# The first lane's value on TensorE, and one score sum over four lanes, in a scan of attention-like combinations

**Profiler page.** How to read it: one execution, slowest core, us unless ns; L and a number is a source line. 1 busy time by engine, 2 the same in 40 slices (tenths; PEclk the granted TensorE clock), 3 DMA queues, 4 the chain that set the end, 5 groups by cost and what they waited for, 6 DMA issues and landing times. The chain is left out here.

```text
span 847.1 us, 12216 instructions
## 1 busy us (share of the span) xinstructions
PE 692.7 (82%) x3930; PEld 519.9 (61%) x3930; DVE 607.6 (72%) x889; ACT 281.6 (33%) x746; POOL 656.3 (77%) x524
## 2 busy tenths in 40 slices
PE   6769998989888988888888777667768979999790
PEld 4558766646555655555555555434435979999790
DVE  5667699999999998998997589997887460000303
ACT  3332322222222322222225641112213556656360
POOL 6799589998888988988987584789880667777751
PEclk9889999999899998998998979799988989999896
DMA  9920010110110110110210000121114348787864
GB/s 275 184 68 26 26 51 25 50 50 26 50 51 26 50 50 26 50 50 26 50 38 14 26 26 27 38 72 48 49 40 117 99 142 225 203 236 229 270 189 158
DMA packets 56516, 73.15 MB, mean 86 GB/s; under 512 B 7156, under 2 KB 32804, under 8 KB 56456
## 3 DMA queue, kind: packets, MB, share of 16 engines
q1 hardware_dynamic: 50728, 62.76, 27.2%
q0 software_dynamic: 4544, 9.38, 3.1%
q10 hardware_dynamic: 1184, 0.24, 0.1%
HBM read 34.72 MB, written 16.66 MB: 61 GB/s over the span
## 5 line engine op out<-in xcount | busy, mean ns | idle before, releaser
L1146 PE MATMUL ps_h<-terms,eye 128*128 128x512 f32 x480 | 248.8, 674 | 71.8 <-DVE terms L1524 71.8
L693 POOL TENSOR_TENSOR prod<-left,keys 128x768 f32<-128x768 f32 x124 | 222.5, 1817 | 7.7 <-POOL keys L661 4.7
L1146 PEld LDWEIGHTS ps_h<-terms,eye 128*128 128x128 f32 x480 | 98.6, 216 | 195.3 <-issue 183.6
L959 ACT ACTIVATE z_sq<-ps_h 128x512 f32<-128x512 f32 x80 | 47.7, 597 | 279.1 <-PE ps_h L1146 279.1
L1524 DVE TENSOR_TENSOR terms<-att,ps_v 128x1024 f32<-128x1024 f32 x120 | 139.0, 1213 | 0.4
L702 POOL TENSOR_TENSOR q_sb<-left,z 128x512 f32<-128x512 f32 x60 | 74.8, 1270 | 50.0 <-DVE z L1500 50.0
L1457 DVE TENSOR_REDUCE score<-prod 128x48 f32<-128x1536 f32 x62 | 105.7, 1744 | 2.3 <-POOL prod L693 2.3
L1691 DVE TENSOR_TENSOR v_sb<-v_sb,q_sb 128x1024 f32<-128x1024 f32 x4 | 4.9, 1237 | 136.7 <-DMA q_sb<-back_y 136.7
L747 POOL DMA_INDIRECT back_y<-prod,back_row x78 | 77.7, 996 | 31.3 <-issue 18.9
L1157 PEld LDWEIGHTS ps_v<-w_scan,both_t 128*128 128x128 f32 x640 | 79.8, 198 | 33.0 <-issue 23.2
L1157 PE MATMUL ps_v<-w_scan,both_t 128*128 128x128 f32 x640 | 82.0, 283 | 18.1 <-ACT both_t L892 15.7
(11 more groups left out here) (231 smaller groups left out, 1010.5 us busy)
## 6 DMA issues: line engine op xcount, KB each, us to landing
w_now<-in_L_ffn_w_dram SPq DMA_DIRECT2D x78, 256.0 KB
left<-q_sb SPq DMA_DIRECT2D x36, 224.0 KB
prod<-sorted_h SPq DMA_DIRECT2D x18, 260.0 KB, 3.5
sorted_h<-terms SPq DMA_DIRECT2D x2, 1300.0 KB, 21.7
sorted_h<-terms SPq DMA_DIRECT2D x2, 1235.0 KB, 19.5
x_sb<-in_L_attn_x_dram SPq DMA_DIRECT2D x4, 512.0 KB, 6.5
v_sb<-back_y SPq DMA_DIRECT2D x4, 512.0 KB, 4.6
q_sb<-back_y SPq DMA_DIRECT2D x4, 512.0 KB, 5.9
```

What stands on the lines that cost most here:

```text
L693: tt(prod[:, n % 2, :, l], l4[:, :, l:l + 1, :].to_broadcast([P, J, KEYS, HD]), keys[:], ALU.mult).then_inc(pool_prod, 1)
L1146: last = nc.tensor.matmul(ps_h[:, half], eye[:], terms[:, half * J // 2:(half + 1) * J // 2, :, m], start=(m == 0), stop=(m == KEYS - 1))
```

**Old kernel.**

| what | value |
|---|---|
| median of 3 runs | 849.62 us (848.31 to 850.2) |
| profiled execution: its own time, its span | 849.19 us, 847.1 us |
| granted TensorE clock, mean | 0.918 |
| TensorE busy | 692.7 us (82%) |
| VectorE busy | 607.6 us (72%) |
| GpSimd busy | 656.3 us (77%) |
| ScalarE busy | 281.6 us (33%) |
| products of both_t with the scan's weight, L1157, x640 | 82.0 us |
| sums of terms in PSUM, L1146, x480 | 248.8 us |

**Computes.**

```python
def _combine(left, right, W):
    q = left.reshape(B, T, LANES, hd)
    k = right.reshape(B, T, LANES, hd)
    v = ((left + right) @ W).reshape(B, T, LANES, hd)
    scores = jnp.einsum('btld,btmd->btlm', q, k) * hd ** (-0.5)
    att = jax.nn.softmax(scores, axis=-1)
    z = jnp.einsum('btlm,btmd->btld', att, v)
    denom = (1.0 + jnp.arange(LANES, dtype=z.dtype))[None, None, :, None]
    z = _rms_norm(z) / denom
    return left + z.reshape(B, T, C)

def _pscan2(x, W, identity):
    d = 1
    while d < T:                       # 10 levels
        ident = jnp.broadcast_to(identity, (B, d, C))
        shifted = jnp.concatenate([ident, x[:, :-d]], axis=1)
        x = _combine(shifted, x, W)
        d *= 2
    return x
```

**Modification.** Three things. The first lane of v is no longer a column block of the product that VectorE reads: TensorE adds it straight into ps_h, with eight matmuls a stage of both_t by a weight that holds the first lane four times (add_first), and VectorE's addition of it to the last terms goes. Since both_t is now read twice, it gets two buffers, and ScalarE adds the scan's identity element to its first rows while it copies (bias), where a small matmul did that before. In early stages one reduction over all four lanes replaces two reductions over two lanes each; it waits for the last lane's product.

```diff
     def sums_until(n):
-        return sum(3 if waits_for_neighbour(m) else 2 for m in range(n + 1))
+        return sum(3 if waits_for_neighbour(m) else 1 for m in range(n + 1))
...
-        both_t = sb("both_t", [P, J * P])
+        both_t = sb("both_t", [P, 2, J * P])
...
             def both_out(n):
-                if n >= 1:
-                    act.wait_ge(v_full, v_use[order[n - 1]] + 1)
-                evacuate(both_t, order[n])
+                d = 1 << order[n][1]
+                rows = max(d // J, 1)
+                if n >= 2:
+                    act.wait_ge(first_added, n - 1)
...
+                for half in range(2):
+                    first, last = half * J // 2, (half + 1) * J // 2
+                    new = slice(first, max(first, min(d, last)))
+                    old = slice(new.stop, last)
+                    act.wait_ge(t_full, t_use[order[n]] + half + 1)
+                    if new.stop > first:
+                        out = nc.scalar.activation(into[:, new, 0:rows], summed_t[:, new, 0:rows], ACT.Identity,
+                                                   bias=ident_col[:])
+                        out = nc.scalar.activation(into[:, new, rows:], summed_t[:, new, rows:], ACT.Copy)
+                    if last > old.start:
+                        out = nc.scalar.activation(into[:, old], summed_t[:, old], ACT.Copy)
+                    out.then_inc(t_free, 1)
...
-                    if new:
-                        at = ps_t[:].rearrange("p (j t) -> p j t", j=J)[:, new[0]:new[-1] + 1, 0:first_rows]
-                        last = nc.tensor.matmul(at, ident_row[0:1, :], ones[0:1, 0:1].to_broadcast([1, len(new) * first_rows]),
-                                                start=False, stop=True)
...
+            def add_first(n):
+
+                if n == 0:
+                    pe.wait_ge(w_first_ready, 1)
                 if n >= 1:
                     pe.wait_ge(own_scaled, n)
+                for j in range(J):
+                    half, at = divmod(j, J // 2)
+                    last = nc.tensor.matmul(ps_h[:, half, at * C:(at + 1) * C], both_t[:, n % 2, j * P:(j + 1) * P],
+                                            w_first[:], start=at == 0, stop=False)
+                last.then_inc(first_added, 1)
...
-                                                start=(m == 0), stop=(m == KEYS - 1))
+                                                start=False, stop=(m == KEYS - 1))
...
-                    last = nc.tensor.matmul(ps_v[:, j * width:(j + 1) * width], src_t[:, j * P:(j + 1) * P], rhs,
-                                            start=True, stop=True)
+                    last = nc.tensor.matmul(ps_v[:, j * C:j * C + KEYS * HD], both_t[:, n % 2, j * P:(j + 1) * P],
+                                            w_scan[:, HD:], start=True, stop=True)
...
             for n in range(STAGES):
-                products(both_t, w_scan[:], order[n], C, order[n])
+                differences_of_v(n)
...
                     both_transposed(n + 1)
+                add_first(n)
                 add_terms(n)
...
-            def sum_products(n, lanes):
-
-                dve.wait_ge(pool_prod, LANES * n + lanes.stop)
-                nc.vector.tensor_reduce(score[:, n % 2, :, lanes, 1:], prod[:, n % 2, :, lanes], AX,
-                                        ALU.add).then_inc(summed, 1)
+            def sum_products(n):
+
+                dve.wait_ge(pool_prod, LANES * (n + 1))
+                nc.vector.tensor_reduce(score[:, n % 2, :, :, 1:], prod[:, n % 2], AX, ALU.add).then_inc(summed, 1)
...
                 for m in range(KEYS):
-                    last = tt(terms[:, :, :, m], att[:, s, :, :, m:m + 1].to_broadcast([P, J, LANES, HD]),
-                              v4[:, :, 1 + m:2 + m].to_broadcast([P, J, LANES, HD]), ALU.mult)
-                    if m < KEYS - 1:
-                        last.then_inc(terms_ready, 1)
-                after(step(last))
-                tt(terms[:, :, :, 2], terms[:, :, :, 2], v4[:, :, 0:1].to_broadcast([P, J, LANES, HD]),
-                   ALU.add).then_inc(v_free, 1)
+                    tt(terms[:, :, :, m], att[:, s, :, :, m:m + 1].to_broadcast([P, J, LANES, HD]),
+                       v4[:, :, m:m + 1].to_broadcast([P, J, LANES, HD]),
+                       ALU.mult).then_inc(terms_ready if m < KEYS - 1 else v_free, 1)
...
                 elif n < STAGES:
-                    sum_products(n, slice(0, 2))
-                    sum_products(n, slice(2, LANES))
+                    sum_products(n)
                     soften(n)
```

More of the change, by code:

```diff
@@ L116, in adaln_block @@
         w_scan = sb("w_scan", [P, P])
+        w_first = sb("w_first", [P, P])
+        ident_col = sb("ident_col", [P, 1])
         gate = sb("gate", [P, E])
@@ L253, in adaln_block @@
         next_done, next_copied, next_t_copied = sem("next_done"), sem("next_copied"), sem("next_t_copied")
-        norm_sum, norm_total, norm_ready, w_scan_ready = (
-            sem("norm_sum"), sem("norm_total"), sem("norm_ready"), sem("w_scan_ready"))
+        norm_sum, norm_total, norm_ready, w_scan_ready, w_first_ready = (
+            sem("norm_sum"), sem("norm_total"), sem("norm_ready"), sem("w_scan_ready"), sem("w_first_ready"))
         t_full, t_free, v_full, v_free = sem("t_full"), sem("t_free"), sem("v_full"), sem("v_free")
@@ L277, in adaln_block @@
             sem("keys_ready"), sem("pool_prod"), sem("summed"), sem("terms_ready"))
-        shifted_ready, expo_ready, z_full, zsq_ready = (
-            sem("shifted_ready"), sem("expo_ready"), sem("z_full"), sem("zsq_ready"))
+        shifted_ready, expo_ready, z_full, zsq_ready, first_added = (
+            sem("shifted_ready"), sem("expo_ready"), sem("z_full"), sem("zsq_ready"), sem("first_added"))
         arg_ready, guess_ready, root_ready, own_scaled, half_ready, state_ready = (
@@ L554, in weights @@
                              w1[bass.ds(e, 1)].rearrange("a c f -> c (a f)")).then_inc(w1_in[g % WEIGHT_BUFFERS], 16)
-            sp.wait_ge(ident_in, 16)
+            sp.wait_ge(ident_in, 32)
             def load(q):
@@ L866, in _ @@
                           .to_broadcast([P // 2, C])).then_inc(ident_in, 16)
+            act.dma_start(ident_col[:], identity.rearrange("(c a) -> c a", a=1),
+                          allow_slow_non_contiguous=True).then_inc(ident_in, 16)
             nc.scalar.preload_act_table_set("natural_log_exp_and_others")
@@ L962, in both_out @@
             def both_out(n):
-                if n >= 1:
-                    act.wait_ge(v_full, v_use[order[n - 1]] + 1)
-                evacuate(both_t, order[n])
+                d = 1 << order[n][1]
[3 more added lines that the diff above has]
+                if n == 0:
+                    act.wait_ge(ident_in, 32)
+                into = both_t[:, n % 2].rearrange("p (j t) -> p j t", j=J)
+                summed_t = ps_t[:].rearrange("p (j t) -> p j t", j=J)
+                for half in range(2):
[10 more added lines that the diff above has]
+                    out.then_inc(t_free, 1)
             def h_t_free(use):
@@ L1115, in both_transposed @@
                 pe.wait_ge(shifts_ready, 1 + SHIFTS)
-                pe.wait_ge(ident_in, 16)
                 for half in range(2):
                     slots = range(half * J // 2, (half + 1) * J // 2)
-                    new = [j for j in slots if j < d]
                     for j in slots:
@@ L1123, in both_transposed @@
                             last = nc.tensor.matmul(into, q_sb[:, b, j], eye_and[:, level - 3], start=j == slots[0],
-                                                    stop=False)
+                                                    stop=j == slots[-1])
                         else:
@@ L1127, in both_transposed, with add_terms @@
                             last = nc.tensor.matmul(into, q_sb[:, b, (j - d) % J], eye[:] if j >= d else wrap[:],
-                                                    start=False, stop=j == slots[-1] and not new)
-                    first_rows = max(d // J, 1)
-                    if new:
-                        at = ps_t[:].rearrange("p (j t) -> p j t", j=J)[:, new[0]:new[-1] + 1, 0:first_rows]
-                        last = nc.tensor.matmul(at, ident_row[0:1, :], ones[0:1, 0:1].to_broadcast([1, len(new) * first_rows]),
-                                                start=False, stop=True)
+                                                    start=False, stop=j == slots[-1])
                     last.then_inc(t_full, 1)
-            def add_terms(n):
+            def add_first(n):
+                if n == 0:
+                    pe.wait_ge(w_first_ready, 1)
                 if n >= 1:
                     pe.wait_ge(own_scaled, n)
+                for j in range(J):
[3 more added lines that the diff above has]
+                last.then_inc(first_added, 1)
+            def add_terms(n):
                 for m in range(KEYS):
```

(22 more changed lines are left out.)

**Estimate beforehand.** The prediction took a loop between VectorE and GpSimd to bound the early stages. From 849.6 us, +32 for early stages and -6 for late ones, experts untouched, gave 876 us, range 863 to 888.

**After the run.** Run time went up by 4.2%.

The changed kernel took 885.25 us (median; 884.54 to 886.47) against 849.69 us (848.31 to 850.2) for the kernel before beside it: ratio 1.0423, 95% interval 1.0404 to 1.0441, so 35.6 us slower.

What follows compares the result with a forecast made beforehand.

Steps and rivals of the forecast that it cites:

- The price of a stage: Early stages, after the change: 6.03 + 3.40 + 4.53 = 14.0 us; some 27 of 31 pay 1.2 us each, +32 us.
- small steps: VectorE in early stages, from the maximum of the scores to the released addition on GpSimd: 4.53 us.
- The addition taken from VectorE lies outside the loop: Early stages: removing VectorE's 1.22 us addition to the last terms saves nothing; VectorE idles about 2.5 us a stage.
- What bounded the kernel before: Early stages before: a VectorE-GpSimd loop, not VectorE's load alone, 6.03 + 1.7 + 4.53 = 12.3 us.
- TensorE's added matmuls fit in: TensorE's eight added matmuls, about 2 us a stage, fit into the longer early stage.
- The late stages' gain of 6 us: Nine late stages: addition gone, clock perhaps kept up for the sum of terms; 0 to 1.7 us each, -6 us.
- The strongest way to the other side: Early stages: GpSimd's products early enough, loop not binding, VectorE's 1.2 us a stage saved until GpSimd limits; near 820 us.

**Why the prediction was right.**

The main cause of the loss is the single sum over four lanes. With that alone the kernel took 883.7 us, 34.4 us more than before; with the rest of the change alone it took 841.57 us, 7.7 us less; with both 885.25 us. So the rest of the change gains something only where the two sums are kept. VectorE cannot begin the joined sum until GpSimd has multiplied the last lane, and GpSimd cannot multiply the last two lanes until it has added z of the stage before, which VectorE gives it. So the whole sum, 3.35 us, comes into that round trip, where 1.75 us of it stood when the first half could run beside GpSimd. The loop takes 13.96 us a stage, against 12.38 us with the two sums put back. When the two sums were kept and only the first one's start was moved behind the last lane, the kernel took 887.59 us (one run), so it is the wait that costs, not the long instruction.

- **The price of a stage.** Forecast: 6.03 us on GpSimd, 3.40 us of sum, 4.53 us of small steps, together 14.0 us, 1.2 us above before. Measured 13.96 us, and 32.0 us more over the early stages where 27 stages of 1.2 us, 32 us, were forecast. Right in mechanism and size for the kernel after.
- **The addition taken from VectorE lies outside the loop.** Right. With the one sum and the addition both there, VectorE waited 1.47 us a stage for the last product; with the addition gone it waited 2.73 us, the 1.22 us longer. VectorE's busy time fell by 48.5 us over the program and none of it showed.
- **What bounded the kernel before.** The forecast put the loop, not VectorE's load alone, at the bottom of the stages before. That was wrong by a narrow margin: the load won. VectorE waited 0.1 us in 300 us for GpSimd's products and 7.0 us for the squares of z, and the shortest stages took 12.46 us; with 1.22 us of that load taken away and the two sums kept, the loop showed itself at 12.38 us and VectorE waited 1.08 us in it. The forecast of 1.2 us a stage did not suffer: it is 14.0 us less the stage read from the trace (12.5 to 13.0 us), not less the loop of 12.3 us. The longer stages before, up to 14.2 us, waited for TensorE: VectorE's mean square (L1470) waited 1.61 us at 332.64 us for the squares behind a sum of terms that had taken 8.29 us in place of 5.4.
- **TensorE's added matmuls fit in.** Right for the early stages from the third on. In stages 0 and 1 TensorE worked without a gap, the eight matmuls stood with 1.95 us ahead of each sum of terms, and these stages came out 0.8 and 1.0 us longer (stage 1 takes 16.7 us in all four kernels with the first lane on TensorE and 15.7 us in the two without). In the late stages they were partly on the path: at stage 31 (the late stages are 31 to 39, in which only two chains are left) they took 3.76 us against 2.05 at the higher clock, behind the matmuls of the experts' gate, and the sum of terms started 5.58 us behind the first terms where it had been 1.37; the stage took 20.54 us where it had taken 17.71. The timelines before and after, from the first terms on:

```profile
494.97 3.48 DVE L1524 TENSOR_TENSOR terms<-att,ps_v 128x1024 f32<-128x1024 f32 x3
...
496.34 7.08 PE L1146 MATMUL ps_h<-terms,eye 128*128 128x512 f32 x12 [0.85 <-DVE terms L1524]
```

```profile
530.59 3.48 DVE L1551 TENSOR_TENSOR terms<-att,ps_v 128x1024 f32<-128x1024 f32 x3
...
532.62 3.76 PE L1158 MATMUL ps_h<-w_first,both_t 128*128 128x128 f32 x16
...
536.17 5.42 PE L1170 MATMUL ps_h<-terms,eye 128*128 128x512 f32 x12
```

- **The late stages' gain of 6 us.** The one stated term that was mis-sized: measured 1.2 us. The forecast let matmuls added just ahead keep the clock up for the sum of terms, and that sum did take 5.42 us in place of 7.10. But the granted clock over the nine stages fell from 0.87 to 0.81, and the lower clock lay on the matmuls ahead of that sum: the products with the scan's weight took 398 ns each in place of 310 although they are narrower, and the added ones 365. And stages 36 to 38 fell only from 16.77 to 16.39 us, because the score sum then waited for GpSimd's products (3.59 to 3.60 us in each of the three). GpSimd's own work of a late stage, the rows that it scatters for the experts among it, went round in 16.37 us without a wait for another engine, and in 16.09 and 16.18 us in two stages before; the forecast left this limit out. The last stage, which has no products beside it, gained 2.4 us; stages 31 and 32 lost 2.8 and 1.3.
- **The strongest way to the other side**, a loop that does not bind and 820 us, did not come. With the loop shortened again, by putting back the two sums, the kernel reached 841.57 us, where the loop still set the stage at 12.38 us. Not tried: a kernel in which neither the sum nor the transfer of the left state closes a loop.
- **Not forecast.** The time came out 9.3 us above the forecast of 876 us. In the profiled executions 4.8 us are the late stages' missing gain, 3.3 us stand before the z of stage 1, and 1.6 us in the experts. Of the 3.3 us, 1.5 had already passed at the scan's first transpose (68.96 us before, 70.47 after, but 68.85 with the two sums put back, so it does not go with the first lane on TensorE); the other 1.8 are stages 0 and 1, told above. The cause of the 1.5 and the 1.6 us is left open.

The Trainium skill, Perfetto Trace Analysis, section Optimizing Scalar/DVE Operations, says that grouping into larger operations can improve throughput if the engine is saturated. VectorE was nearly that before (it was busy 286.54 of 300 us in 130 to 430 us), and the joined sum did save time on it: 3.35 us against 3.41. The saving was 0.06 us and the later start of the sum cost 1.65 us (14.07 us a stage with the late start, 12.42 without).

**What to carry to other kernels.**

Where two engines hand work back and forth, add up the round trip beside the busy time: an instruction that is split so that its first half starts on the first half of its input is not an overhead to be joined, it is the overlap. When a change takes work off the busiest engine, look up in the trace which wait would grow in its place; here VectorE's load and the loop were within 0.1 us of a tie (12.46 and 12.38 us), and the gain had nowhere to go. The same holds for a reordering: the result that is made later (here the state that the transfers read) may close a longer loop than the one that was opened.

**What the runs showed of the hardware that was not expected.**

In the early stages more matmuls a stage went with a faster sum of terms on TensorE. The tables by stretch give, for 130 to 430 us, the busy time of TensorE with its matmul records, of its weight loads, VectorE, ScalarE and GpSimd, then the granted clock, the DMA share and GB/s. First the kernel before, then the same with the one sum alone, the changed kernel, and the first lane on TensorE with the two sums put back:

```profile
130.00:430.00 300.00, 260.27 (x1211) 170.01 (x1212) 286.54 (x376) 75.90 (x188) 267.48 (x165) 0.93 0.14 41
```

```profile
130.00:430.00 300.00, 246.40 (x1121) 160.20 (x1120) 262.56 (x328) 69.53 (x174) 243.17 (x151) 0.89 0.13 37
```

```profile
130.00:430.00 300.00, 255.08 (x1409) 187.86 (x1407) 235.95 (x298) 72.75 (x209) 244.77 (x151) 0.96 0.13 38
```

```profile
130.00:430.00 300.00, 272.86 (x1584) 200.77 (x1583) 268.12 (x367) 84.46 (x241) 276.60 (x171) 1.00 0.15 43
```

In the order of the matmul records, 1121, 1211, 1409 and 1584, the granted clock is 0.89, 0.93, 0.96 and 1.00 of full speed, a mean over the engine's two levels of 1.2 and 2.4 GHz. The mean matmul of the sum of terms took 720, 677, 606 and 592 ns in that order. The first and the third kernel in this order have the same stage of 14.0 us and the single sum, and differ by the first lane on TensorE and what goes with it. With the one sum alone TensorE idled 2.38 to 2.49 us ahead of the terms, and the twelve instructions of the sum took 7.03 to 7.08 us in the three stages read (330 to 372 us); with the eight matmuls in that gap they took 5.32, 5.73 and 5.32 us, the eight themselves 2.05, 3.33 and 2.05 us. With two sums the kernel with the first lane on TensorE has none of the irregular long stages of before (all of stages 3 to 27 took 12.37 to 12.40 us), and VectorE's wait for the squares of z, 7.0 us in 300 before, is 0.0. That is a part of its 7.7 us; how much of it is the clock and how much the addition taken from VectorE was not separated. The Trainium skill, TensorE: Matmul & The Clock Gate, Part 1, describes the lower clock as the engine's resting state, which activity releases; these four rows agree. The number of matmuls does not decide by itself: in the late stages there were 580 records in place of 468, and the granted clock fell from 0.87 to 0.81.
